# Lists of the routed experts made group by group, and the shared MLP two batches ahead

**Profiler page.** How to read it: one execution, slowest core, us unless ns; L and a number is a source line. 1 busy time by engine, 2 the same in 40 slices (tenths; PEclk the granted TensorE clock), 3 DMA queues, 4 the chain that set the end, 5 groups by cost and what they waited for, 6 DMA issues and landing times. The chain is left out here.

```text
span 1031.6 us, 30690 instructions
## 1 busy us (share of the span) xinstructions
PE 794.6 (77%) x9969; PEld 588.8 (57%) x9969; DVE 738.5 (72%) x2232; ACT 497.7 (48%) x1719; POOL 552.9 (54%) x950
## 2 busy tenths in 40 slices
PE   1999999999954888349999999999971149887780
PEld 0677777777731566337767767767750126655560
DVE  2789999999969333137888888888868774676334
ACT  1777777777730112026676676676650014233220
POOL 2576444444312477376676676676510065777772
PEclk9999999999975899759999999999985559999985
DMA  5121211111122243034233343343210022666657
GB/s 145 56 82 69 73 69 68 68 68 68 66 79 60 51 136 96 4 109 126 91 131 107 112 129 100 115 129 98 87 56 3 23 69 67 185 182 174 176 169 213
DMA packets 98743, 100.83 MB, mean 98 GB/s; under 512 B 24510, under 2 KB 76076, under 8 KB 98658
## 3 DMA queue, kind: packets, MB, share of 16 engines
q1 hardware_dynamic: 92002, 90.09, 28.3%
q0 software_dynamic: 6656, 9.66, 3.4%
HBM read 60.84 MB, written 44.17 MB: 102 GB/s over the span
## 5 line engine op out<-in xcount | busy, mean ns | idle before, releaser
L543 ACT ACTIVATE P<-bank,mx 128x120 f32<-128x120 f32 x1024 | 277.2, 426 | 43.1 <-DVE mx L780 43.0
L448 PE MATMUL bank<-ident,P 128*120 128x128 f32 x1024 | 165.9, 285 | 32.6 <-ACT P L543 30.2
L780 DVE TENSOR_REDUCE mx<-bank 128x4 f32<-128x480 f32 x256 | 149.8, 647 | 6.0 <-PE bank L435 3.7
L448 PEld LDWEIGHTS bank<-ident,P 128*120 128x120 f32 x1024 | 107.2, 138 | 77.1 <-ACT P L543 42.2
L607 POOL TENSOR_SCALAR rs<-mv 128x1 f32<-128x1 f32 x128 | 28.9, 226 | 174.5 <-DVE mv L762 174.4
L464 PE MATMUL bank<-PT,Vb 120*32 120x128 f32 x2048 | 105.9, 279 | 0.0
L1554 POOL DMA_INDIRECT xg<-token_rows,tokens x64 | 67.1, 1049 | 70.7 <-DVE tokens L1608 49.8
L464 PE MATMUL bank<-PT,headcols 120*32 120x128 f32 x2048 | 102.8, 273 | 0.0
L634 POOL TENSOR_TENSOR Qm<-qf,qmask 128x512 f32<-128x512 f32 x64 | 66.6, 1041 | 65.7 <-ACT qf L527 64.1
L425 PE MATMUL bank<-bp,identb 128*128 128x480 bf16 x384 | 100.2, 372 | 1.2 <-POOL bp L626 1.2
L1564 POOL DMA_INDIRECT expert_sums<-y,sum_rows x64 | 72.3, 1130 | 27.6 <-issue 18.6
(11 more groups left out here) (239 smaller groups left out, 1798.1 us busy)
## 6 DMA issues: line engine op xcount, KB each, us to landing
expert_sums<-zeros SPq DMA_DIRECT2D x32, 512.0 KB, 3.5
choice_rows<-zeros SPq DMA_DIRECT2D x32, 384.0 KB, 2.4
yrows<-choice_rows SPq DMA_DIRECT2D x32, 384.0 KB, 3.1
XT<-expert_sums SPq DMA_DIRECT2D x16, 512.0 KB, 6.8
XS<-expert_sums SPq DMA_DIRECT2D x16, 512.0 KB, 6.8
w<-in_w13T SPq DMA_DIRECT2D x8, 704.0 KB, 4.0
token_rows<-payload SPq DMA_DIRECT2D x32, 128.0 KB, 1.7
ctx<-in_ctxT SPq DMA_DIRECT2D x64, 60.0 KB, 2.1
```

What stands on the lines that cost most here:

```text
L448: mm = nc.tensor.transpose(TB[r % 2][0:KV, S * j:S * j + S], t.P[:, r, j, :], t.ident[:])
L543: e = nc.scalar.activation(t.P[:, r, j, :], heads(SC[r])[:, j, :], ACT.Exp, bias=t.mx[:, G * r + j:G * r + j + 1], scale=-1.0)
L780: ve.tensor_reduce(t.mx[:, G * r:G * r + G], heads(SC[r]), AX.X, ALU.min).then_inc(ev.mins, 1)
```

**Old kernel.**

| what | us |
|---|---|
| median of 3 runs | 1032.5 (1032.11 to 1033.32) |
| the profiled execution | 1033.34 |
| its span in the trace | 1031.6 |
| PE busy | 794.6 (77%) |
| DVE (VectorE) busy | 738.5 (72%) |
| POOL (GpSimd) busy | 552.9 (54%) |
| ACT (ScalarE) busy | 497.7 (48%) |

**Reference program.**

```python
scores = softmax(xf @ gate_w.T); _, idx = top_k(scores + gate_b, 6)
weights = take_along_axis(scores, idx, axis=1)
flat_e = idx.reshape(-1); order = argsort(flat_e)
se = flat_e[order]; pos = arange(T * K) - starts[se]; tok = order // K
xb = zeros((64, 64, D)).at[se, pos].set(xf[tok], mode='drop')
h = silu(einsum('ecd,eid->eci', xb, w1)) * einsum('ecd,eid->eci', xb, w3)
yb = einsum('eci,edi->ecd', h, w2)
y = zeros_like(xf).at[tok].add(yb[se, pos] * wf[:, None])   # kept places only
z = silu(xf @ ws1.T) * (xf @ ws3.T) @ ws2.T                 # shared MLP, 176 hidden
return (y + z).reshape(shape)
```

**Modification.** The lists of the first three groups are made before the loop over groups, each as its own step, and that of group g + 3 inside group g. `tiles` works on one group (2 tile columns) at a time in place of two. The picks have one PSUM bank (7) in place of three in turn, and each waits for the count of the one before; the experts' outputs Y also have one bank in place of two. The order of the banks that hold the running counts is another. The shared MLP's hidden products run two batches ahead of the groups (AHEAD = 2), so batches 0 and 1 come before the loop, and the projection of batch g + 1 stands between the turning of group g's rows and its first product. Nothing that is computed changes.

```diff
-    CUM = ps[4:8]
+    CUM = ps[7], ps[5], ps[4], ps[6]
-    PICK = ps[5:8]
-    Z, Y, TP = ps[4], (ps[5], ps[7]), ps[6]
+    Z, Y, TP, PICK = ps[4], ps[5], ps[6], ps[7]
+    AHEAD = 2
+    LISTS = 3
+    order = [(b, c) for b in range(AHEAD) for c in range(2)]
+    for g in range(NG):
+        order.append(("expert", g))
+        if g + AHEAD < NB:
+            order += [(g + AHEAD, 0), (g + AHEAD, 1)]
...
             def picks(n):
                 k = 2 * n
-                pe.wait_ge(l_tiles, k // 8 + 1)
-                pe.wait_ge(l_cumb, max(k // 8 + 1, n % 3 + 2))
-                if n >= 3:
-                    pe.wait_ge(l_counted, 2 * (n - 2))
+                pe.wait_ge(l_tiles, n // 2 + 1)
+                pe.wait_ge(l_cumb, n // 4 + 1)
+                if n >= 1:
+                    pe.wait_ge(l_counted, 2 * n)
...
             def places(g):
                 if g == 0:
-                    pe.wait_ge(l_counted, NK)
+                    pe.wait_ge(l_cumb, 4)
...
             def outputs(g):
-                if g >= 2:
-                    pe.wait_ge(r_yo, g - 1)
+                if g >= 1:
+                    pe.wait_ge(r_yo, g)
...
-            pe.wait_ge(l_tiles, 1)
+            pe.wait_ge(l_cumb, 1)
             hidden(0, 1)
-            for n in range(NK // 2):
-                picks(n)
+            picks(0)
+            picks(1)
+            hidden(1, 0)
+            picks(2)
+            picks(3)
+            project(0)
+            hidden(1, 1)
+            picks(4)
+            picks(5)
             for g in range(NG):
-                project(g)
-                if g + 1 < NB:
-                    hidden(g + 1, 0)
                 places(g)
+                if g + AHEAD - 1 < NB:
+                    project(g + AHEAD - 1)
                 expert_hidden(g)
-                if g + 1 < NB:
-                    hidden(g + 1, 1)
+                if g + AHEAD < NB:
+                    hidden(g + AHEAD, 0)
+                if g + LISTS < NG:
+                    picks(2 * (g + LISTS))
                 outputs(g)
+                if g + AHEAD < NB:
+                    hidden(g + AHEAD, 1)
+                if g + LISTS < NG:
+                    picks(2 * (g + LISTS) + 1)
...
-            def tiles(j):
-                cols = slice(4 * j, 4 * j + 4)
-                ranks = t.slotno[:, 0:CAP].unsqueeze(1).broadcast_to([128, 4, CAP])
-                wide = lambda x: x[:, cols].unsqueeze(2).broadcast_to([128, 4, CAP])
+            def tiles(g):
+                cols = slice(2 * g, 2 * g + 2)
+                ranks = t.slotno[:, 0:CAP].unsqueeze(1).broadcast_to([128, 2, CAP])
+                wide = lambda x: x[:, cols].unsqueeze(2).broadcast_to([128, 2, CAP])
...
+            def counted_tokens(g):
+                count(2 * g)
+                count(2 * g + 1)
+                tokens(g)
...
-            for j in range(4):
-                keep_counts(j)
-                tiles(j)
+            keep_counts(0)
+            tiles(0)
+            keep_counts(1)
+            counted_tokens(0)
             gated(0, 0)
-            for n in range(NK // 2):
-                count(n)
-                if n % 2 == 1:
-                    tokens(n // 2)
             gated(0, 1)
+            keep_counts(2)
+            tiles(1)
+            keep_counts(3)
+            counted_tokens(1)
+            tiles(2)
+            gated(1, 0)
+            gated(1, 1)
+            add_shared(0)
+            counted_tokens(2)
             for g in range(NG):
-                add_shared(g)
-                if g + 1 < NB:
-                    gated(g + 1, 0)
                 weights_and_rows(g)
+                if g + LISTS < NG:
+                    tiles(g + LISTS)
...
+                if g + AHEAD - 1 < NB:
+                    add_shared(g + AHEAD - 1)
+                if g + AHEAD < NB:
+                    gated(g + AHEAD, 0)
                 scale(g)
+                if g + LISTS < NG:
+                    count(2 * (g + LISTS))
+                if g + AHEAD < NB:
+                    gated(g + AHEAD, 1)
+                if g + LISTS < NG:
+                    count(2 * (g + LISTS) + 1)
+                    tokens(g + LISTS)
```

More of the change, by code:

```diff
@@ L941, in experts0_block @@
     H3 = ps[1], ps[3]
-    CUM = ps[4:8]
+    CUM = ps[7], ps[5], ps[4], ps[6]
     FIRST = ps[3][:, 0:E0 // 4]
-    PICK = ps[5:8]
-    Z, Y, TP = ps[4], (ps[5], ps[7]), ps[6]
-    def use(b, c):
[L949 to L961, removed]
+    Z, Y, TP, PICK = ps[4], ps[5], ps[6], ps[7]
[6 more added lines that the diff above has]
+            order += [(g + AHEAD, 0), (g + AHEAD, 1)]
+    def use(b, c):
+        return order.index((b, c))
+    users = [(r_u, y + 1) if x == "expert" else (s_u, 2 * x + y + 1) for x, y in order]
+    last_uses = [order.index(("expert", g)) for g in range(NG)]
     def pair(n):
@@ L1027, in picks @@
                 k = 2 * n
-                pe.wait_ge(l_tiles, k // 8 + 1)
-                pe.wait_ge(l_cumb, max(k // 8 + 1, n % 3 + 2))
-                if n >= 3:
-                    pe.wait_ge(l_counted, 2 * (n - 2))
+                pe.wait_ge(l_tiles, n // 2 + 1)
+                pe.wait_ge(l_cumb, n // 4 + 1)
+                if n >= 1:
+                    pe.wait_ge(l_counted, 2 * n)
                 for h in range(2):
                     q = (k + h) // 2
-                    mm = nc.tensor.matmul(PICK[n % 3][:, 129 * h:129 * h + 129],
+                    mm = nc.tensor.matmul(PICK[:, 129 * h:129 * h + 129],
                                           t.tile_of[:, q, 2 * h:2 * h + 2, :].rearrange("p e r -> p (e r)"),
@@ L1049, in project @@
                 if b == 0:
-                    pe.wait_ge(l_cumb, 1)
+                    pe.wait_ge(l_cumb, 3)
                 else:
@@ L1084, in outputs @@
                 pe.wait_ge(r_w2[g % 2], 16 * (g // 2 + 1))
-                if g >= 2:
-                    pe.wait_ge(r_yo, g - 1)
+                if g >= 1:
+                    pe.wait_ge(r_yo, g)
                 for e in range(GE):
                     h = CAP * (e % 2)
-                    mm = nc.tensor.matmul(Y[g % 2][h:h + CAP, D * (e // 2):D * (e // 2) + D],
+                    mm = nc.tensor.matmul(Y[h:h + CAP, D * (e // 2):D * (e // 2) + D],
                                           t.gT[:, g % 2, CAP * e:CAP * e + CAP], t.w2[:, g % 2, e, :],
@@ L1119, in silu @@
                 nc.scalar.activation(t.silu[:, n % 2, :], pair(n)[0][0:I0, :], ACT.Silu).then_inc(s_e, 1)
-            silu(0, 0)
-            silu(0, 1)
+            for b in range(AHEAD):
+                silu(b, 0)
+                silu(b, 1)
             for g in range(NG):
-                if g + 1 < NB:
-                    silu(g + 1, 0)
                 act.wait_ge(r_T, g + 1)
@@ L1133, in _ @@
                 nc.scalar.activation(t.silu[:, n % 2, :], pair(n)[0][0:I0, :], ACT.Silu).then_inc(r_e, 1)
-                if g + 1 < NB:
-                    silu(g + 1, 1)
+                if g + AHEAD < NB:
+                    silu(g + AHEAD, 0)
+                    silu(g + AHEAD, 1)
         @block.vector
@@ L1185, in count @@
                 for h in range(2):
-                    bank = PICK[n % 3][:, 129 * h:129 * h + 129]
+                    bank = PICK[:, 129 * h:129 * h + 129]
                     ve.tensor_scalar(t.place_junk[:, 2 * (n % 3) + h, :], bank[:, 0:128], t.place_rank[:], bank[:, 128:129],
@@ L1214, in scale @@
                     dve.wait_ge(placed[g % 2], 64 * (g // 2))
-                ve.tensor_tensor(t.yo[:, g % 2, :, :], Y[g % 2][:, :].rearrange("p (k d) -> p k d", k=4),
+                ve.tensor_tensor(t.yo[:, g % 2, :, :], Y[:, :].rearrange("p (k d) -> p k d", k=4),
                                  t.wt[:, 4 * g:4 * g + 4].unsqueeze(2).broadcast_to([128, 4, D]),
@@ L1243, in _ @@
                                  ALU.mult).then_inc(r_u, 1)
-                if g + 1 < NB:
-                    gated(g + 1, 1)
+                if g + AHEAD - 1 < NB:
+                    add_shared(g + AHEAD - 1)
+                if g + AHEAD < NB:
+                    gated(g + AHEAD, 0)
                 scale(g)
+                if g + LISTS < NG:
+                    count(2 * (g + LISTS))
+                if g + AHEAD < NB:
+                    gated(g + AHEAD, 1)
+                if g + LISTS < NG:
+                    count(2 * (g + LISTS) + 1)
+                    tokens(g + LISTS)
             c.end()
```

**Estimate beforehand.** It took the expert block as bound by lists made before any expert works, then by PE and POOL sharing the limit; -6.1 - 0.9 - 1.5 = -8.5 us gave 1024.0 us, range 1020.5 to 1028.5.

**Effect.** Faster: a run takes 1.5% less time than it did.

| | before | after |
|---|---|---|
| median, us | 1032.35 (10 runs, 1029.02 to 1033.32) | 1015.62 (9 runs, 1012.79 to 1022.07) |
| profiled execution / its span, us | 1033.34 / 1031.6 | 1013.22 / 1011.5 |
| ratio after : before | | 0.985, 95% interval 0.9825 to 0.9875 |

The account below looks back on a forecast made before the run.

Parts of the forecast that it names:

- the start: Expert block up to the first placing: first fetch 7 us earlier, first placing near 347 us, 6.1 us earlier than 353.13.
- the turning of the first rows near 337 us: Before the first group's products: places(0) expected near 337 us, with six picks and one more shared MLP half ahead.
- the slow pace: PE's second shared product, at the start: 3.71 us for four matmuls, against 1.9 us later.
- The loop: Groups of the expert loop: 10.7 us each, 0.18 less over five full groups, -0.9 us.
- the wait for xpT: PE's wait in each group of the loop: filled by the projection, -0.78 us.
- the wait for uT: PE's wait in each group, 0.47 us before: grows by about 0.15 with less work before it.
- the 0.45 put down for the picks: In each group of the loop: two picks add about 0.45 us.
- The end: Groups 6 and 7: no shared hidden product, 1.9 us, partly taken by waits; -1.5 us in the sum.
- The way to the other side: Expert block: longer groups and a slow first one cost 8 + 4 us against 8.5, so 1036 us; slower 0.07.
- VectorE late in each group: Five groups of the loop: merged lists add about 3.5 us of VectorE work, so a group lasts 12.5 us.
- PE slow through the first group: First group of experts: PE stays at the slow pace through it, the 4 in the 8 + 4 us cost.

**Why the prediction was right in direction and wrong in size.**

- **The cause.** The kernel is 16.7 us faster mainly because the first group of experts no longer waits for the lists of all eight. The first scaled rows went out at 338.3 us of the span in place of 353.1. With that part of the change alone, and the shared MLP woven as before, they went out at 340.4, and the kernel took 1021.3 us against 1031.4, 10.1 us less: the largest part of the gain, shown by itself. Of the 12.7 us at the first placing, 2.8 are products that ran at a higher clock than before, and 9.9 are list work taken from ahead of it. The forecast named this mechanism.
- **What the other part adds.** The shared MLP run two batches ahead took 1035.7 us alone, 4.3 us slower than before, and yet on top of the group-wise lists it is worth 6.6 us (16.7 less 10.1; 5 us by the ratios; the two differences are from different sets of runs, so this is good to a few us). In the traces the block ends 6.8 us earlier with it than with the lists alone, and they show where. 2.1 us are there at the first placing. Ahead of the first group the shared products go into PE's waits for masks (4.54 and 2.76 us with the lists alone), and the projection and the product behind it then take 3.9 us in place of 6.3 at the higher clock, so the first rows are turned at 328.9 in place of 331.8 us although one more product is done by then. The groups are 0.25 us shorter (10.76 against 11.01 us), and the last two groups carry less: 16.7 us from first placing to first placing, against 20.1 with the lists alone (0.6 of that was a low clock) and 19.5 before.
- **Why it loses time alone.** With all lists still ahead, the first group must wait for the last count anyway, and the two waits just before it (1.94 and 1.33 us) are followed by a first group at half clock. With those waits filled with products whose results nobody reads, the same arrangement took 1032.2 us against 1032.0 for before: the loss was the clock, and nothing is won.
- **The step that failed: the start, priced at 6.1 us, measured 14.8.** The forecast put the turning of the first rows near 337 us; it came at 328.9. The main mis-sized term is PE's work ahead of it. The forecast had the first of these products at the slow pace, as before (3.71 us for four matmuls), and gave no pace for the other two. In the changed kernel PE waited 1.20 us and not 3.70 ahead of that product, and its clock was still high: 1.95 us. The projection of batch 0 took 2.02 us, 3.75 before, and the last product ahead of the loop 1.88, where its like took 3.55. These are 1.8 + 1.7 + 1.7 = 5.2 of the 8.7 us by which the first placing was missed: 1.8 us by a pace that the forecast states, and 3.4 us only if its 337 us had the other two at that pace as well, as they were before. The trace has all three on the path: the first pick started as the first product ended, and VectorE waited 1.04 us for the last one's silu, ahead of the counts for which the last pick waited 2.71 us. Of the remaining 3.5 us, 0.6 lie ahead of the first fetch, some 2.3 between it and the turning, and 0.6 behind that. The forecast gave no sum for the picks and counts in these stretches (a pick with its count took 1.3 us, from 314.1 to 315.4), so which step was priced too high stays open.
- **Was it the clock, then?** In part. With nothing moved, and only idle PE filled with products that nobody reads, the projection of the kernel before took 2.02 us and the product behind it 1.88. Its first placing came 4.1 us earlier, of which 0.7 were there ahead of the first fill, and the kernel was 2.2 us faster by its ratio of 0.9979 (0.9967 to 0.9991). So the clock is about a third of the 14.8 us of the start by the durations (5.2 us), and not the main cause of the gain.
- **The loop.** Forecast 10.7 us for a group, measured 10.75, before 10.87. That the projection would fill the wait for xpT, that the wait for uT would grow and that the picks would take some of it back was right. That the sum came out was partly luck: the wait for uT grew by 0.47 us, not 0.15, and what came in beside it took 0.2 us, not the 0.45 put down for the picks.
- **The end.** Forecast -0.9 for five groups and -1.5 for the last two, measured -0.6 and -2.8, so -3.4 in place of -2.4 us in the profiled execution. But this term depends on the execution: with the clock low in the last group its first placing came 10.1 us after that of the group before, with it high 6.5 us. Then the 3.4 us are gone.
- **The way to the other side.** It named two things: VectorE late in each group, and PE slow through the first group. The first did not happen: tiles and counts on VectorE left the experts' product without a wait. The second did not happen in the changed kernel, but it did where only the shared MLP was moved: the experts' first product took 4.86 us against 2.65, and that kernel was slower than before.
- **The clock from one execution to the next.** In this block the granted clock fell behind waits of PE. At the end of the block it fell right behind a wait of 1.40 us in one execution, and not behind the same wait in another: the last group's first product took 4.93 us in the one and 2.69 in the other. The Trainium skill, "TensorE: Matmul & The Clock Gate", section "What's actually happening", says that the ramp to the full clock is variable from run to run, as it depends on the phase of a counter that runs free of the kernel. It says this of the ramp at the start of a kernel. The traces here show that the fall varies too, and not what it depends on.
- **What stays open.** The whole change has a spread of 1012.8 to 1022.1 us, before 1029.0 to 1033.3. In the changed kernel the slower executions had the lower mean clock over the span: 0.913 to 0.916 in the seven up to 1015.6 us, 0.903 to 0.910 in the four from 1017.5 to 1022.1. A slow last group costs about 4 us where it occurs. Filling those waits left a run of 1021.5, so it isn't all; the second layer's experts, unchanged, took between 142.7 and 149.8 us in the eight traces. How often each occurs was not measured. Nor was the changed kernel run with its start held at the low clock, so the 5.2 us above are read from durations and not from a run.

**What to carry to other kernels.**

Where a serial preparation stands ahead of a pipelined loop, count what the first iteration needs of it and move the rest inside; here it paid even though the loop's own period got longer (11.0 us for 10.9, for 12.7 us won at the first placing). Price PE's work in the new order by the waits that it will have in the new order, not by the clock that the old trace shows at that place. And test the parts of a joint change separately: one of these two was worth nothing, or less, without the other.

**What the runs showed of the hardware.**

- The granted clock is part of the price of a short wait. Four 512-column f32 matmuls took 1.95 us behind a wait of 1.20 us and 3.71 us behind one of 3.70 us, at nearly the same place (312.3 and 314.6 us). Behind waits of 1.00 and 1.65 us, with one short pick between them, four such matmuls took 3.62 us (at 317.3 us of the changed kernel).
- At the end of the block the same wait of 1.40 us left the clock high in one execution and low in another, 3.6 us apart in one group of experts. That alone makes part of the spread of the changed kernel's times.
- Fills are not free. Ten 128-column f32 products took 2.40 us, more than the 1.33 us wait that they were to fill. With the twelve ahead of them they made the projection 1.8 us later, over a third of the 5.0 us that the clock brought.
